# Attention without a loop over row tiles, and TensorE's small work of a head placed behind the score products

**Profiler page.** How to read it: one execution, slowest core, us unless ns; L and a number is a source line. 1 busy time by engine, 2 the same in 40 slices (tenths; PEclk the granted TensorE clock), 3 DMA queues, 4 the chain that set the end, 5 groups by cost and what they waited for, 6 DMA issues and landing times. The chain is left out here.

```text
span 927.3 us, 26967 instructions
## 1 busy us (share of the span) xinstructions
PE 836.5 (90%) x8866; PEld 727.6 (78%) x8866; DVE 696.5 (75%) x1518; ACT 650.5 (70%) x1004; POOL 298.8 (32%) x681
## 2 busy tenths in 40 slices
PE   5799999979989997996997999976699999999993
PEld 4578888858867885885885888865699999999992
DVE  6888888858876885884886788863877878787860
ACT  5599898868877895894886888952456566656640
POOL 6111332522433423333252243232023323242423
PEclk9899999979998998997998999996899999999997
DMA  9920210220201202012022020063346565656412
GB/s 289 267 42 3 42 37 20 53 55 2 54 26 31 52 8 50 18 37 55 2 53 49 8 54 14 14 219 104 110 125 202 138 204 131 217 128 198 105 13 25
DMA packets 55866, 75.38 MB, mean 81 GB/s; under 512 B 5408, under 2 KB 48576, under 8 KB 55744
## 3 DMA queue, kind: packets, MB, share of 16 engines
q1 hardware_dynamic: 46016, 56.90, 19.4%
q0 software_dynamic: 9728, 16.86, 11.4%
HBM read 66.25 MB, written 16.92 MB: 90 GB/s over the span
## 5 line engine op out<-in xcount | busy, mean ns | idle before, releaser
L908 PE MATMUL ps<-ident,scores 128*128 128x128 f32 x2048 | 285.0, 283 | 33.3 <-issue 30.3
L908 PEld LDWEIGHTS ps<-ident,scores 128*128 128x128 f32 x2048 | 232.9, 144 | 88.0 <-issue 41.3
L500 ACT COPY probsT<-ps 128x512 f32<-128x512 f32 x384 | 212.7, 587 | 107.4 <-PE ps L908 107.4
L474 ACT ACTIVATE scores<-scores,row_min 128x2048 f32<-128x2048 f32 x127 | 256.0, 2016 | 1.6 <-DVE row_min L707 1.6
L685 DVE CUSTOM_DVE_ANT_0 scores<-ps,mask 128x1024 f32<-128x1024 f32 x128 | 156.6, 1223 | 56.6 <-PE ps L891 44.3
L707 DVE CUSTOM_DVE_ANT_0 scores<-ps,mask,row_min 128x1024 f32<-128x1024 f32 x128 | 164.3, 1283 | 26.7 <-DVE row_min L685 18.0
L891 PE MATMUL ps<-keysT,queriesT 96*128 96x512 f32 x512 | 156.2, 422 | 9.3 <-DVE row_min L707 5.1
L927 PE MATMUL ps<-probsT,values 128*32 128x128 f32 x4096 | 142.2, 281 | 0.8 <-DVE outT L829 0.8
L1294 POOL DMA_INDIRECT out<-y_sb,ids x48 | 74.1, 1543 | 172.1 <-DVE y_sb L1449 162.3
L927 PEld LDWEIGHTS ps<-probsT,values 128*32 128x32 f32 x4096 | 107.0, 112 | 23.1 <-issue 22.6
L1340 ACT ACTIVATE hid<-ps,b1T 128x320 f32<-128x320 f32 x128 | 67.7, 529 | 78.3 <-PE ps L1517 55.0
(11 more groups left out here) (201 smaller groups left out, 1087.1 us busy)
## 6 DMA issues: line engine op xcount, KB each, us to landing
w_raw<-in_L_ffn_W SPq DMA_DIRECT2D x32, 1024.0 KB, 7.3
mask<-in_adj POOLq DMA_DIRECT2D x16, 512.0 KB, 6.9
slots_x<-probsT SPq DMA_DIRECT2D x16, 260.0 KB, 5.1
x_in_sb<-slots_x SPq DMA_DIRECT2D x16, 260.0 KB, 2.7
scores<-in_L_gnn_x SPq DMA_DIRECT2D x4, 512.0 KB, 9.8
x_q<-in_x SPq DMA_DIRECT2D x16, 128.0 KB, 2.1
probsT<-in_x SPq DMA_DIRECT2D x1, 2048.0 KB, 16.7
values<-in_L_gnn_v SPq DMA_DIRECT2D x1, 2048.0 KB, 18.2
```

Of the source, the lines that this page charges most:

```text
L474: nc.scalar.activation(buf, buf, ACT.Exp, bias=row_min[:, 1, g % 4:g % 4 + 1], scale=-1.0, accum_out=row_sum[:, bass.ds(t * H + g, 1)]).th ...
L500: nc.scalar.copy(probsT[:, g, BPG * grp:BPG * grp + BPG, :], t_ps[grp % 2][:, :].rearrange("p (c n) -> p c n", n=P)).then_inc(act_ev, 1)
L908: last = nc.tensor.transpose(t_ps[grp % 2][:, i * P:i * P + P], scores[:, h % SM, m:m + P], ident[:, :])
```

**Timings so far.**

| | before |
|---|---|
| time, median of 3 runs | 924.94 us (924.32 to 926.84) |
| the profiled execution: its time, its span | 929.26 us, 927.3 us |
| TensorE (PE) busy | 836.5 us, 90% |
| VectorE (DVE) busy | 696.5 us, 75% |
| ScalarE (ACT) busy | 650.5 us, 70% |
| GpSimd (POOL) busy | 298.8 us, 32% |
| instructions | 26967 |
| mean granted clock of TensorE | 0.95 |

**Reference program.**

```python
# x1 = layernorm(x); q, k, vv are (8 heads, 2048, 32)
scores = jnp.einsum('hnd,hmd->hnm', q, k)
scores = jnp.where(adj > 0, scores, NEG_FILL)
attn = jax.nn.softmax(scores, axis=-1)
out = jnp.einsum('hnm,hmd->hnd', attn, vv)
...
x = x + gnn(layernorm(x), x2, v, adj)
# experts, on xf = layernorm(x)
logits = xf @ Wg + bg
w, idx = jax.lax.top_k(logits, 2)
...
for e in range(16):
    h = jax.nn.gelu(xf @ W1[e] + b1[e], approximate=False)
    y = h @ W2[e] + b2[e]
    out = out + combine[:, e:e + 1] * y
x = x + out
```

**Modification.**

`tiles` no longer opens a loop: a Python `for` writes out tiles 1 to 14 in straight-line code, for every engine, so that tile numbers are constants in it. In TensorE's program of the attention the two halves of the next head's scores now stand ahead of the small work of the step (rows, logits, queries, output) and not behind it. No operation is added or taken away.

```diff
@@ -176,15 +176,12 @@
         if not isinstance(value, int) or value > 0:
             eng.wait_ge(s, value)
 
-    def tiles(eng, step):
+    def tiles(step):
 
 
         step(FIRST, 0, 0)
-        step(MID, 1, 1)
-        step(MID, 2, 0)
-        with eng.Fori(3, NT - 2, 2) as it:
-            step(MID, it, 1)
-            step(MID, it + 1, 0)
+        for it in range(1, NT - 1):
+            step(MID, it, it % 2)
         step(LAST, NT - 1, 1)
 
     def to_route(it):
@@ -241,7 +238,7 @@
                 sp.dma_start(x1_t[it - 1], x1_sb[:, :]).then_inc(x1_out, 16)
 
         pad_regions()
-        tiles(sp, tile)
+        tiles(tile)
         sp.wait_ge(x1_ready, NT - 1)
         sp.dma_start(x_res[:, :], x_t[NT - 1]).then_inc(xr_in, 16)
         sp.wait_ge(t_done, GRP * (H * NT - 2))
@@ -414,7 +411,7 @@
                 pool.indirect_dma_start(out=slots_x[:, :], out_offset=bass.IndirectOffsetOnAxis(ap=last_of[:, i, k:k + 1], axis=0),
                                         in_=last_rows[i][:, k, :], in_offset=None).then_inc(scattered, 16)
 
-        tiles(pool, tile)
+        tiles(tile)
         pool.wait_ge(q_tr, 2 * NT)
         nc.gpsimd.memset(last_rows[1][:, :, WT + 1:WIDTH], 0.0).then_inc(pads_zero, 1)
         ts(last_row_id[:, :], row_id[:, :], float(P), None, ALU.add).then_inc(last_id, 1)
@@ -511,7 +508,7 @@
             act.wait_ge(last_step, routed(r, DIFF))
             nc.scalar.activation(ediff[:, :], diff[:, :], ACT.Exp).then_inc(ediff_ready, 1)
 
-        tiles(act, tile)
+        tiles(tile)
         exponential(NT - 1, H - 1)
         for grp in ACT_GROUPS:
             copy_group(NT - 1, H - 2, grp)
@@ -828,7 +825,7 @@
             dve.wait_ge(o_tr, NT - 1)
             nc.vector.tensor_copy(out=outT[:, half, :], in_=o_ps[:, 0:P]).then_inc(outT_ev, 1)
 
-        tiles(dve, tile)
+        tiles(tile)
         slot_free(dve, NT - 1, H - 1)
         last_stats(NT - 2)
         copy_group(NT - 1, H - 2, 2)
@@ -1003,6 +1000,9 @@
                 if prev is not None:
                     transpose_probs(*prev, 2)
                     transpose_probs(*prev, 3)
+                if ahead:
+                    score(*nxt, 0)
+                    score(*nxt, 1)
                 if h == 2 and to_route(it) is not None:
                     transpose_rows(to_route(it), 2 * NT if phase == DRAIN else 2 * it + 2)
                 if h == 3 and to_route(it) is not None:
@@ -1013,11 +1013,8 @@
                     transpose_out(phase, it - 1)
                 if phase != DRAIN and h == 0:
                     transpose_queries(it, 1)
-                if ahead:
-                    score(*nxt, 0)
-                    score(*nxt, 1)
-
-        tiles(pe, tile)
+
+        tiles(tile)
         last = NT - 1
         transpose_probs(last, H - 2, 0)
         transpose_probs(last, H - 2, 1)
```

**After the run.** Run time went down by 5.0%.

The kernel after takes 878.88 us (median of 4 runs, 878.09 to 880.27) against 925.49 us before (median of 4, 924.32 to 926.84): a ratio of 0.9498 with a 95% interval of 0.9478 to 0.9517, or 46.6 us less. The forecast was 880 us, 873 to 888.

What follows compares the result with a forecast made beforehand. The prediction took TensorE to bound the attention, with no slack to absorb the stops at backward jumps. From 925 us it took 43 us for five jumps and 2 us for the new order, giving 880 us, between 873 and 888 us.

Steps and rivals of the forecast that it cites:

- A backward jump costs 8.6 us, and five of them 43 us: Attention loop: 13.64 us with a jump against 5.01 us without; the 8.63 us difference, five times, makes 43 us.
- The gaps are TensorE's and the other queues' instructions, fetched again: Attention loop, 60 to 620 us: ten issue waits, 30.3 us, read as five backward jumps with two refetch gaps each.
- The unrolled tiles run as tiles 1 and 2 did, and the fetching keeps up: Attention: straight-line code shows no gap of this kind, so unrolled tiles should run as tiles 1 and 2 did.
- The busy window of 34.80 us: Straight-line attention, head 6 of tile 1 to head 6 of tile 2: TensorE busy throughout, at a granted clock of 1.00.
- The expert stage kept its time: Expert stage: it keeps its loops and its time.
- The scenario of 990 us: Attention rival: straight-line fetching falls behind, 8.6 us thirteen times instead of five, about 990 us; slower was given 0.02.
- The new order gives 1 to 2 us by earlier scores: Attention: scores up to half a microsecond earlier at five heads a tile may shrink row_min waits; gain 1 to 2 us.
- Inside the loop TensorE is as dense as in straight-line code: Attention loop: TensorE is as dense as in straight-line code, except that it stops where the loop jumps back.

**Why the prediction was right.**

The main cause of the 46.6 us is that TensorE no longer jumps back over a body of code that it has to fetch again. When TensorE alone was put back into the loop of two tiles a pass, with all else in straight-line code, the kernel took 921.5 us, 42.6 us more than the 878.9 us after, for five jumps.

- *A backward jump costs 8.6 us, and five of them 43 us.* This was right in size. In the trace of the kernel before, the five tiles with a jump were 8.5, 8.3, 9.0, 10.3 and 8.5 us longer than those without, 44.6 us in all; with TensorE's loop alone put back, a jump cost 8.5 us in the medians. Of a jump 5.5 to 6.9 us are gaps (3.7 and 1.9 us at the first one). The rest fits work at a lower clock: 32 value products took 1.94 us right behind the gaps, against 1.08 us in stretches at a granted clock of 1.00, and the granted clock was 0.50 and then 0.58 in the 10 us from 200 us on.
- *The gaps are TensorE's and the other queues' instructions, fetched again.* The first half was right, the second wrong. With TensorE alone in the loop both gaps are there, 3.23 and 1.70 us at the first jump and ten in all; with the other four engines in the loop and TensorE in straight-line code there is none. The jump itself isn't dear: with one tile a pass TensorE makes eleven jumps, and the kernel took 878.4 us. There the queue that carries TensorE's instructions moved 25 packets in the whole execution, against 63 in straight-line code and 78 with two tiles a pass. With four tiles a pass and two jumps it took 896.9 us, 9.0 us a jump. The Trainium skill (Runtime: NRT & Kernel Launch, section Instruction fetch mechanics) says that a taken branch whose target is not in the current window of two pages stalls until the target page is fetched. The runs agree that a jump out of what is held stalls (8.5 us) and one inside does not. They do not agree with two pages: by the same section a page is 256 instructions, and a body of some 880 matmuls and weight loads was still held. The Trainium skill (Advanced Engine Details and Errata, section Control Flow Timing) gives about 51 ns for a branch and 108 ns for one that compares. Eleven of the dearer kind would be 1.2 us, an estimate by that page. No run shows so small a time: with eleven jumps the kernel took 878.4 us (877.9 to 880.0) and without one 878.9 us (878.1 to 880.3).
- *The unrolled tiles run as tiles 1 and 2 did, and the fetching keeps up.* Right. From tile 3 to tile 13 a tile takes about 33.05 us at a granted clock of 1.00, with no issue gap in TensorE; the two stretches before took 32.6 and 32.9 to 33.0 us in both kernels. (The busy window of 34.80 us that the forecast called one tile, from head 6 of tile 1 to head 6 of tile 2, is 2 us wider than that tile.) The expert stage kept its time, as forecast: from the last of the attention's output transposes to the end it is 304.4 us before and 304.3 us after. The scenario of 990 us, a stop in every tile, did not come.
- *The new order gives 1 to 2 us by earlier scores.* This step was wrong; it gives nothing. The unrolled kernel with the old order took 878.7 us against 878.9, and the looped kernel with the new order 925.6 us against 925.1 (ratio 1.0004, 0.9982 to 1.0026). TensorE's 3.7 us of waits for the row minimum (twelve, once a tile), which this step meant to shrink, did not come from the place of the scores. With all engines looping they were still there under the new order, 4.4 us in eleven waits; with straight-line code they are gone under either order.
- *Inside the loop TensorE is as dense as in straight-line code.* Not quite, and the sum has no term for it. Tiles without a jump also became shorter, from 33.45 to 33.05 us, about 5 us over the attention. That comes from the loops of the other engines: with only those put back and TensorE straight, a tile without a jump took 33.48 us and the kernel 893.0 us. In the loop VectorE starts the second half of head 7's scores behind a gap of 0.26 us, in which it waits for nothing that the profile shows, and TensorE waits for it; in straight-line code that gap is gone. The instruction starts 0.37 us later in its tile than in straight-line code, 0.22 us of it by the longer gap and 0.15 us by a longer wait of VectorE for ScalarE. What fills the gap, and which of the four engines' loops brings it, was not tried.

That the total came out within 1.1 us is in part luck: the forecast's 2 us for the order, which brought nothing, stood where shorter tiles brought about 5 us. The 43 us for the jumps rest on one jump of a trace in which they ran from 8.3 to 10.3 us. The costs of the two kinds of loops do not add: 42.6 us (TensorE alone) and 14.1 us (the others alone) make 56.7 us, but the kernel with both is only 46.2 to 46.7 us slower. It fits that the other engines' jumps fall into the time in which TensorE stands anyway.

**What to carry to other kernels.**

A loop over a large body costs whatever the engine has to fetch again when it jumps back, and on the bottleneck engine also the stretch at a lower clock behind the gap. Look for "issue" waits that come once a pass, and compare a tile with a jump to one without. Unrolling is one cure; a body short enough to stay held is another: here TensorE's loop of one tile a pass was as fast as straight-line code. It pays to ask this for each engine by itself, since other engines with slack cost far less (14 us here against 43).

**What the runs showed of the hardware that was not expected.**

- One tile of TensorE's code (33.0 us, about 440 matmuls and as many weight loads) is held between passes, with 25 packets of its instructions in the whole execution. Two tiles a pass are not, with 78 packets, even more than the 63 of straight-line code: three more for each of five jumps. What the extra packets hold, and where between one tile and two the limit lies, the runs do not show. The Trainium skill (Runtime: NRT & Kernel Launch, section Instruction fetch mechanics) gives TensorE 2048 instructions of instruction memory. An estimate by that page: one tile, some 880 matmuls and weight loads, takes less than half of it and two nearly all, before waits and the code fetched ahead are counted, so the runs fit that figure. They do not fit the window of two pages of 256 instructions that the same section gives, since a body of one tile is longer than that.
- TensorE's stop has two gaps, 3.23 us before five transposes and 1.70 us before the other three in the run where it alone jumps. The same five and three stand at every jump of the kernel before and of the runs in which TensorE alone loops over two or four tiles. The code behind a jump seems to come in pieces; the profile does not show what each gap waited for.
- With the other engines in their loop, tiles without any jump are 0.4 us longer as well. Of this 0.26 us is a gap of VectorE in which it waits for nothing that the profile shows.
